# Macaron block with routed experts: the table of tiles calculated in four placed pieces on VectorE in place of one

## The diff under test

The 35 steps of `table_cols` keep their order, their operations and their waits on each other, but are placed as four pieces: `count_big` (steps 1 to 9), `pick_big` (10 to 16), `count_rest` (17 to 25) and `table_cols` (26 to 35). The plan's length for them goes from 7.5 for the whole to 3.0, 2.4, 3.2 and 3.6. Other VectorE pieces may be placed between them; `weights` of the next stage's first routing must now follow `count_rest`, and `count_big` the `turn_tab` of the stage before.

```diff
@@ -123,7 +123,7 @@
                  silu=0.62, yev=0.62, xta_hi=1.2, gelu=2.0, absolute=1.05, exp=2.1, ln=2.1, gate_gelu=1.9, ot=1.6),
         POOL=dict(rootR=1.7, rootA=1.7, scatter=5.1, gather=5.1),
         DVE=dict(small_lo=0.6, w_lo=0.69, group_p=0.5, stats=1.85, xs_lo=1.25, scores=0.8, groups=1.85, experts=2.3,
-                 slots=1.5, weights=2.2, table_cols=7.5, table=0.3, prod=0.7, shared_sum=0.7, combine=3.3,
+                 slots=1.5, weights=2.2, count_big=3.0, pick_big=2.4, count_rest=3.2, table_cols=3.6, table=0.3, prod=0.7, shared_sum=0.7, combine=3.3,
                  statsA=1.85, xta_lo=1.4, add_bias=1.4, gate_bias=0.7, finish=1.25,
                  dense_weights=1.6, dense_sum=1.1, kv_mask=0.45, mix=3.0, gate_out=1.45, residual=1.4))
     MOVES = dict(wload=0.8, load=1.6, store=1.6, zero_rows=5.5, xload=3.2, ystore=0.85, scatter=1.7, gather=1.7)
@@ -242,7 +242,10 @@
             self.route_pieces(r)
         for q in range(len(self.stage)):
             last = self.stage[q]["routings"][-1]
-            piece("table_cols", q, ("weights", last))
+            piece("count_big", q, ("weights", last), *[("turn_tab", q - 1)] * (q > 0))
+            piece("pick_big", q, ("count_big", q))
+            piece("count_rest", q, ("pick_big", q))
+            piece("table_cols", q, ("count_rest", q))
             piece("turn_tab", q, ("table_cols", q))
             piece("table", q, ("turn_tab", q))
         for p in range(RING_P):
@@ -287,7 +290,7 @@
         q = self.stage_of(r)
         new = q > 0 and r == self.stage[q]["routings"][0]
         piece("slots", r, ("rank", r), *[("table_cols", q - 1)] * new)
-        piece("weights", r, ("slots", r))
+        piece("weights", r, ("slots", r), *[("count_rest", q - 1)] * new)
         for t in range(TT):
             piece("scatter", (r, t), ("slots", r), *[("next", "scatter", (r, t - 1) if t else (SPARSE[sparse_before(r) - 1], TT - 1))] * (was or t > 0))
         piece("store", ("R", r), ("shared_sum", (r, 1)))
@@ -1641,67 +1644,75 @@
                     out=dense_comb[:, DENSE.index(r)], in0=slots[:], scalar=ROUTE_SCALE * HALF * INV_W,
                     in1=wrec[:].unsqueeze(2).broadcast_to([P, TT, E]), op0=ALU.mult, op1=ALU.mult))
 
-            def table_cols(q):
+            def table_link(q, k, ins):
+                ins.then_inc(table_step, 1)
+                dve.wait_ge(table_step, TABLE_STEPS * q + k)
+
+            def count(q, k, steps, out):
+                table_link(q, k, dve.tensor_tensor(fills, held[:].unsqueeze(2).broadcast_to([P, E, E]),
+                                                   steps[:].unsqueeze(1).broadcast_to([P, E, E]), ALU.is_gt))
+                table_link(q, k + 1, dve.tensor_reduce(out[:], fills, AX_X, ALU.add))
+
+            def sum_up(q, k, counts, out):
+                table_link(q, k, dve.tensor_tensor(fills, counts[:].unsqueeze(1).broadcast_to([P, E, E]), upto[:], ALU.mult))
+                table_link(q, k + 1, dve.tensor_reduce(out[:], fills, AX_X, ALU.add))
+
+            def pick(q, k, ends, number, first, out):
+                table_link(q, k, dve.tensor_scalar(ended[:], ends[:], number[:, 0:1], None, ALU.is_le))
+                table_link(q, k + 1, dve.tensor_reduce(out[:, 0:1], ended[:], AX_X, ALU.add))
+                table_link(q, k + 2, dve.tensor_scalar(of_tile[:], expert[:], out[:, 0:1], None, ALU.is_equal))
+                table_link(q, k + 3, dve.tensor_tensor(of_tile[:], of_tile[:], first[:], ALU.mult))
+                table_link(q, k + 4, dve.tensor_reduce(out[:, 1:2], of_tile[:], AX_X, ALU.add))
+
+            def count_big(q):
                 region = float(stage[q]["region"])
...
                 dve.wait_ge(route_step, routed_before(last_route[q] + 1))
                 if q:
                     dve.wait_ge(tab_turned, q)
+                table_link(q, 1, dve.tensor_scalar(held[:], expert[:], region, SLOT + 1.0, ALU.mult, ALU.add))
+                table_link(q, 2, dve.tensor_tensor(held[:], base[:], held[:], ALU.subtract))
                 n_big = float(stage[q]["big"])
...
-                link(1, dve.tensor_scalar(held[:], expert[:], region, SLOT + 1.0, ALU.mult, ALU.add))
-                link(2, dve.tensor_tensor(held[:], base[:], held[:], ALU.subtract))
-                count(3, big_steps, big_of)
-                sum_up(5, big_of, upto_big)
-                link(7, dve.tensor_tensor(ahead_big[:], upto_big[:], big_of[:], ALU.subtract))
+                count(q, 3, big_steps, big_of)
+                sum_up(q, 5, big_of, upto_big)
+                table_link(q, 7, dve.tensor_tensor(ahead_big[:], upto_big[:], big_of[:], ALU.subtract))
                 dve.scalar_tensor_tensor(out=first_row[:], in0=ahead_big[:], scalar=float(BIG), in1=base[:], op0=ALU.mult, op1=ALU.add)
-                link(8, dve.tensor_scalar(used_big[:], upto_big[:], n_big, None, ALU.min))
-                link(9, dve.tensor_scalar(ahead_big[:], ahead_big[:], n_big, None, ALU.min))
-                pick(10, upto_big, tile_no, first_row, t_big)
-                link(15, dve.tensor_tensor(used_big[:], used_big[:], ahead_big[:], ALU.subtract))
+                table_link(q, 8, dve.tensor_scalar(used_big[:], upto_big[:], n_big, None, ALU.min))
+                table_link(q, 9, dve.tensor_scalar(ahead_big[:], ahead_big[:], n_big, None, ALU.min))
+
+            def pick_big(q):
+                pick(q, 10, upto_big, tile_no, first_row, t_big)
+                table_link(q, 15, dve.tensor_tensor(used_big[:], used_big[:], ahead_big[:], ALU.subtract))
                 dve.scalar_tensor_tensor(out=rest_base[:], in0=used_big[:], scalar=-float(BIG), in1=base[:], op0=ALU.mult, op1=ALU.add)
-                link(16, dve.scalar_tensor_tensor(out=held[:], in0=used_big[:], scalar=-float(BIG), in1=held[:], op0=ALU.mult, op1=ALU.add))
-                count(17, slot_steps, n_of)
-                link(19, dve.tensor_scalar(held[:], held[:], -float(E * SLOT), None, ALU.add))
-                count(20, slot_steps, n_more)
-                link(22, dve.tensor_tensor(n_of[:], n_of[:], n_more[:], ALU.add))
-                sum_up(23, n_of, upto_n)
+                table_link(q, 16, dve.scalar_tensor_tensor(out=held[:], in0=used_big[:], scalar=-float(BIG), in1=held[:],
+                                                           op0=ALU.mult, op1=ALU.add))
+
+            def count_rest(q):
+                n_big = float(stage[q]["big"])
+                count(q, 17, slot_steps, n_of)
+                table_link(q, 19, dve.tensor_scalar(held[:], held[:], -float(E * SLOT), None, ALU.add))
+                count(q, 20, slot_steps, n_more)
+                table_link(q, 22, dve.tensor_tensor(n_of[:], n_of[:], n_more[:], ALU.add))
+                sum_up(q, 23, n_of, upto_n)
                 dve.tensor_scalar(t_big[:, 1:2], t_big[:, 1:2], big_row[:, 0:1], -1.0 - BIG, ALU.add, ALU.add)
                 dve.tensor_scalar(small_no[:], tile_no[:], -n_big, None, ALU.add)
                 dve.tensor_scalar(is_small[:], tile_no[:], n_big, None, ALU.is_ge)
-                link(25, dve.scalar_tensor_tensor(out=first_row[:], in0=upto_n[:], scalar=-float(SLOT), in1=rest_base[:],
-                                                  op0=ALU.mult, op1=ALU.add))
-                pick(26, upto_n, small_no, first_row, t_small)
+                table_link(q, 25, dve.scalar_tensor_tensor(out=first_row[:], in0=upto_n[:], scalar=-float(SLOT), in1=rest_base[:],
+                                                           op0=ALU.mult, op1=ALU.add))
+
+            def table_cols(q):
+                region, n_big = float(stage[q]["region"]), float(stage[q]["big"])
+                pick(q, 26, upto_n, small_no, first_row, t_small)
                 dve.tensor_scalar(live[:], ended[:, E - 1:E], -1.0, 1.0, ALU.mult, ALU.add)
                 dve.tensor_scalar(dead_row[:], small_no[:], upto_n[:, E - 1:E], region, ALU.subtract, ALU.mult)
                 dve.tensor_scalar(t_small[:, 0:1], t_small[:, 0:1], float(E - 1), None, ALU.min)
...
+                table_link(q, 31, dve.tensor_scalar(t_small[:, 1:2], t_small[:, 1:2], tile_row[:, 0:1], -1.0 - SLOT * n_big,
+                                                    ALU.add, ALU.add))
...
+                table_link(q, TABLE_STEPS, dve.scalar_tensor_tensor(out=t_cols[:], in0=t_small[:], scalar=is_small[:, 0:1],
+                                                                    in1=t_big[:], op0=ALU.mult, op1=ALU.add))
 
             def table(q):
                 dve.wait_ge(tab_turned, q + 1)
@@ -1821,7 +1832,7 @@
 
             plan.walk(dict(small_lo=small_lo, w_lo=w_lo, group_p=group_p, stats=stats, statsA=statsA, xs_lo=xs_lo, xta_lo=xta_lo,
                            scores=scores_, groups=groups_, experts=experts_, slots=slots_, weights=weights_, dense_weights=dense_weights, dense_sum=dense_sum,
-                           table_cols=table_cols, table=table, prod=prod, shared_sum=shared_sum, combine=combine,
```

(15 more changed lines are left out.)

## What the kernel has to compute

```python
def _moe_forward(x, ...):                      # T tokens, E = 16 experts, K = 4, I_MOE = 128, 2 shared
    tidx, tw = _route(x, router_weight, e_bias)      # group-limited top 4 of sigmoid scores
    h = _silu(einsum('th,eih->tei', x, gate_w)) * einsum('th,eih->tei', x, up_w)
    yo = einsum('tei,ehi->teh', h, down_w)
    combine = zeros((T, E)).at[arange(T)[:, None], tidx].add(tw)
    return einsum('te,teh->th', combine, yo) + _mlp(x, sh_gate_w, sh_up_w, sh_down_w)

x = x + 0.5 * ffn(_layernorm(x))
x = x + attn(_layernorm(x))       # q, k = softplus(gelu(x w1) w2); out = q (k^T v), normalised, gated, projected
x = x + 0.5 * ffn(_layernorm(x))
```

## Baseline

| | before |
|---|---|
| time, median of 3 | 1850.71 us (1846.12 to 1855.8) |
| profiled execution: time / span | 1853.54 us / 1851.5 us |
| mean granted TensorE clock | 0.965 of full speed |
| TensorE matmuls busy | 1655.5 us (89%) |
| VectorE busy | 1102.1 us (60%) |
| ScalarE busy | 898.8 us (49%) |
| GpSimd busy | 1046.0 us (56%) |
| chain that ended last | PE 45%, POOL 18%, DVE 13%, issue 10%, SPq 7%, DMA 7% |

### One profiled run, no edit

One profiled execution on the slowest core, in us unless ns is written; L12 is line 12 of the kernel. 1 busy time (PEld: TensorE's weight loads), 2 busy tenths in 40 slices (PEclk: granted clock), 3 DMA queues, 4 the chain that ended last, 5 costly groups with the idle time before them and its releaser, 6 DMA issues.

```text
span 1851.5 us, 39992 instructions
## 1 busy us (share of the span) xinstructions
PE 1655.5 (89%) x12493; PEld 1263.5 (68%) x12493; DVE 1102.1 (60%) x3414; ACT 898.8 (49%) x1381; POOL 1046.0 (56%) x1186
## 2 busy tenths in 40 slices
PE   5757998989899998998999999969999969889999
PEld 4435776767677767876777787747777747767655
DVE  4866467754653575555456555565566576653776
ACT  5322543426376655654656566536556545432111
POOL 2477776777661476525073473454765767750670
PEclk9978999989999999999999999989999989999999
DMA  9537998999764777767595794556988949897350
GB/s 299 195 129 201 249 260 212 246 239 227 214 176 116 179 188 199 176 164 189 132 204 140 167 228 97 150 125 148 228 204 199 223 135 228 217 235 194 112 169 25
DMA packets 502896, 343.39 MB, mean 185 GB/s; under 512 B 333591, under 2 KB 471982, under 8 KB 502702
## 3 DMA queue, kind: packets, MB, share of 16 engines
q1 hardware_dynamic: 456434, 214.92, 48.0%
q0 software_dynamic: 46080, 125.89, 24.5%
q10 hardware_dynamic: 188, 0.03, 0.0%
HBM read 96.37 MB, written 168.82 MB: 143 GB/s over the span
## 4 chain that ended last, share of the span: by engine, by line
PE 45%; POOL 18%; DVE 13%; issue 10%; SPq 7%; DMA 7%; ACT 1%; DVEq 0%; POOLq 0%; ACTq 0%
POOL xd L1468 9%; POOL yg L1482 8%; PE bank L1132 7%; PE bank L985 6%; PE bank L987 5%; PE bank L986 5%; PE bank L1185 5%; SPq L959 4%; DVE xb L1753 3%; DMA yg<-yd,idx 3%; PE bank L1136 3%; PE bank L1075 2%; PE bank L1076 2%; PE bank L1080 2%; PE bank L1147 2%
## 5 line engine op out<-in xcount | busy, mean ns | idle before, releaser
L1468 POOL DMA_INDIRECT xd<-xs,idx x480 | 485.8, 1012 | 435.9 <-DVE picked L1622 179.9
L1482 POOL DMA_INDIRECT yg<-yd,idx x480 | 475.9, 991 | 204.4 <-issue 141.5
L985 PE MATMUL bank<-xtp,gu_hi 128*128 128x128 f16 (+1 forms) x1728 | 373.8, 241 | 27.6 <-DMA xtp<-xd 11.1
L986 PE MATMUL bank<-xtp,gu_hi 128*128 128x128 f16 (+1 forms) x1728 | 372.5, 240 | 0.0
L987 PE MATMUL bank<-xtp,gu_lo 128*128 128x128 f16 (+1 forms) x1728 | 371.8, 240 | 0.0
L1337 ACT ACTIVATE ybuf<-bank 128x512 f32<-128x512 f32 x288 | 171.5, 596 | 365.8 <-PE bank L1132 344.3
L1132 PE MATMUL bank<-dn,h 128*128 x1152 | 305.0, 388 | 14.0 <-DVE h L1714 8.3
L1714 DVE SCALAR_TENSOR_TENSOR h<-bank,h 128x512 f32<-128x512 f32 x240 | 165.5, 690 | 239.9 <-PE bank L987 164.0
L1330 ACT ACTIVATE h<-bank 128x512 f32<-128x512 f32 x240 | 142.0, 596 | 293.0 <-PE bank L1080 164.5
L1753 DVE SCALAR_TENSOR_TENSOR xb<-yg,comb,xb 128x256 f32<-128x256 f32 x480 | 195.4, 479 | 91.1 <-DMA yg<-yd,idx 90.7
L1132 PEld LDWEIGHTS bank<-dn,h 128*128 128x128 f32 x1152 | 203.9, 191 | 52.5 <-issue 25.3
(11 more groups left out here) (240 smaller groups left out, 2786.9 us busy)
## 6 DMA issues: line engine op xcount, KB each, us to landing
yd<-ybuf SPq DMA_DIRECT2D x144, 256.0 KB
yd<-ybuf SPq DMA_DIRECT2D x288, 128.0 KB
xr<-xb SPq DMA_DIRECT2D x30, 512.0 KB, 4.9
xb<-xr SPq DMA_DIRECT2D x30, 512.0 KB, 5.2
xb<-in_attn_x_dram SPq DMA_DIRECT2D x16, 512.0 KB, 5.4
out_dram<-xb SPq DMA_DIRECT2D x16, 512.0 KB, 3.0
xd<-xs,idx POOLq DMA_INDIRECT x480
yg<-yd,idx POOLq DMA_INDIRECT x480
```

Of the source, the lines that this page charges most:

```text
L985: pe.matmul(out_ap, a_hi, b_hi, start=(i == 0), stop=False)
L986: pe.matmul(out_ap, a_hi, b_lo, start=False, stop=False)
L1468: pool.indirect_dma_start(out=xd[buffer_of[q]][:, :], out_offset=bass.IndirectOffsetOnAxis(ap=idx[:, r % SEQS, t, k:k + 1], axis=0), in_=x ...
L1482: pool.indirect_dma_start(out=yg[:, half, t % 2, j].bitcast(U32), out_offset=None, in_=yd[buffer_of[q]][:, :], in_offset=bass.IndirectOffs ...
```

## Measured

Change in run time: -1.5%.

| | before | after |
|---|---|---|
| time, median of 4 | 1853.26 us (1846.12 to 1860.37) | 1826.33 us (1820.06 to 1830.36) |
| ratio to before, 95% interval | | 0.9852 [0.9802, 0.9901] |
| profiled execution: time / span | 1853.54 / 1851.5 us | 1825.63 / 1823.6 us |
| TensorE idle in the span | 1851.5 - 1655.5 = 196.0 us | 1823.6 - 1651.3 = 172.3 us |

A forecast was written before the change was run, and what follows sets the result against it. The prediction took TensorE to bound most of the kernel, its matmuls busy 89% of the span. Of 37 us of waits filled, half given back left about 18 us net: 1850.7 - 18 = about 1833 us, range 1805 to 1864 us.

The forecast's parts named there:

- the length in the plan: At the six tables: 12.2 in place of 7.5 puts the turn later in TensorE's order and other matmuls ahead of it.
- The second reason given: Between the table's pieces: products or sums that free TensorE's banks may run there, in place of after all 35 steps.
- three quarters of 48.7 us filled, 37 us: TensorE's six waits before the turn of the columns, 48.7 us: three quarters filled with other work, 37 us.
- half of it given back: After the filled waits: later waits, tables ending six times about 2 us later and a reshuffled order leave about 18 us net.
- The rival, that the new order would fit worse: Every engine from the first table on: worse-fitting gathers and stage changes lose some 35 us, giving 1868 us; slower, chance 0.18.

## Afterwards

### Why the prediction was right

The forecast was 1833 us within 1805 to 1864, faster with a chance of 0.61; 1826.33 us was measured, 26.9 us less than before where 18 us were forecast. The direction and the place were right, the forecast size was two thirds of the measured one, and one of the two reasons given was wrong.

**Main cause.** Before, VectorE computed each table in one go of 11.0 us, and TensorE, whose gate, up and down products need VectorE's products and sums every few us, had nothing left to do: in the 25 us behind each of the six table starts, 150 us in all, it was idle for 57.8 us. Cut into four pieces, the table lets products, sums and attention pieces run between, and TensorE is idle for 33.1 us there, 24.7 us less. Over four plans with one piece this idle time was 52.1 to 62.8 us, over four plans with four pieces 29.1 to 40.0 us, and the kernels with pieces took 1.4 to 2.1% less time than their partners with one. With the pieces put back to back and everything else kept in the new order, the kernel took 1841.10 us and the gain fell from 1.5% to 0.6%.

**The step that failed: the length in the plan.** The prediction said that the table's length of 7.5 in the plan, where it takes 11.0 us, let TensorE reach the turn of the columns too early, and that a true length would put other matmuls ahead of it. With the length alone set to 12.2 the kernel took 1849.78 us, ratio 0.9999, and the wait for the columns was 51.6 us. With four pieces whose lengths added up to the wrong 7.5 it took 1809.54 us, ratio 0.9801. In the changed kernel's order the first five turns do stand later, by 3 to 20 of TensorE's pieces, but it is the cut and not the length that put them there: with the length alone none did. A late turn only has worth if there is work for the time before it, and the block on VectorE is what withholds that work: put back in one go with the turn left late, it kept TensorE waiting 13.5 us for a product at the fifth table, where before it had waited 12.8 us at the turn. The second reason given, that products and sums which free TensorE's banks run between the pieces, was the right one.

**The term "three quarters of 48.7 us filled, 37 us".** Too large as a count of work: 24.7 us in the windows. The 48.7 us that TensorE waited for the columns were the name of a stall that is not tied to the turn. With the old order kept, the table cut into it and the turn moved later, the wait at the turn fell to 9.1 us and the time stayed at 0.9979 of before: TensorE was still idle for 52.7 us of the windows, in place of 57.8, at other instructions. In the changed kernel too, the down products wait 39.0 us for VectorE's product `h` where they waited 23.2 us.

**The term "half of it given back".** The sign was right: the 25 us behind each window have 12.7 us more idle time than before. One part of this term was too small: the tables were to end six times about 2 us later, 12 us; they end 24.3 us later in all (66.3 us before from first to last instruction, 90.7 us after), and their copied rows 36.4 us. What that cost is not the same everywhere. At the third table the columns are turned 32.5 us after its start where it was 11.0, and TensorE is idle for less than 1 us in the 50 us from that start. What the prediction did not have are 11.7 us less idle in the rest of the span and 4.2 us less busy time. So the nearness of the sum is in part luck: the two terms that it had come to 24.7 - 12.7 = 12.0 us, and 15.9 of the 27.9 us between the profiled spans are from elsewhere. TensorE's granted clock in the windows rose, from 0.66, 0.93, 0.86, 0.86, 0.70 and 0.64 of full speed to 0.80, 1.00, 1.00, 1.00, 0.72 and 0.80; at full speed it is 2.4 GHz, and the parts below 1 are stretches at 1.2 GHz during and after the stall. At the first table before, TensorE ran nothing from 108.3 to 121.4 us; the granted clock is 1.00 up to 112 us, 0.50 from 114 to 130 us and 1.00 again from 132 us. That it falls after idle time and comes back with work is also how the Trainium skill, "TensorE: Matmul & The Clock Gate", "What's actually happening", describes the two states; the trace agrees. That the 4.2 us less busy time are from the clock was not isolated; the ten kernels' busy times, of the same 12493 matmuls, lie between 1644.5 and 1663.7 us.

**The rival, that the new order would fit worse.** Orders do scatter. With one piece, three further plans, two of which changed a length by 0.05 or less, gave 0.9932, 0.9999 and 1.0086 of before, 1835.83 to 1872.29 us. The loss of 35 us that the prediction feared from it did not come in any plan with pieces: their four times are 1809.54 to 1827.08 us, all below all four with one piece. The scatter is large enough that the measured 1.5% of one pair, taken alone, could have been half luck.

**Open.** Of the 1.5%, the free places carry 0.9% with the new order held, but only 0.2%, not clear of zero, when cut into the old order. With the pieces back to back TensorE is idle for 193.7 us of the span, nearly the 196.0 us of before; of the 12.5 us that this kernel's profiled span is shorter than that of before, 10.2 are busy time, which no run explains. That the orders of ScalarE, GpSimd and the queues must fit the pieces as well is a likely reason (in the old order ScalarE did 44.14 us of work in the windows, in the changed kernel 58.11 us), but the places of that cut were chosen by hand, and no run tells these two apart.

### What to carry to other kernels

In a kernel with a static order over several engines, look for the longest piece on an engine that others feed from, even if that engine is busy for 60% of the span only: it sets how long the busiest engine can run dry, and to cut it counts for more than to plan it with its true length. Measure a stall by the idle time in a window around it, not by the wait that bears its name, since the wait moves when the order does, and count the idle time of the whole span beside it, since idle time moves out of the window too. And when a planner re-sorts everything after a small edit, compare several plans with and without the edit: here a length changed by 0.02 to 0.05 moved the time by 0.7 to 0.9% on its own.

### What the runs showed of the hardware

The table has little arithmetic: most of its instructions on 128x16 take 0.16 to 0.18 us (a `TENSOR_SCALAR` that reads a scalar from a tile 0.23 us, in the first table once 0.42 us) and those on 128x256, sixteen times as much, 0.42 to 0.46 us. An estimate from these rows: the ten large ones cost some 0.25 us each over a small one, 2.5 us of the 11.0, and the rest is mostly what each of the 43 short instructions in the chain costs whatever its size. The Trainium skill, "VectorE: DVE Perf Modes", in "The TRN2 errata — SBUF-src ops pay a fixed extra latency per instruction", gives (N + 151) / 0.96 ns for an fp32 `tensor_tensor`; an estimate by it is 174 ns for 16 elements and 424 ns for 256, and the trace agrees with both: most of the `TENSOR_TENSOR`s on these sizes took 174 to 177 ns and 424 to 426 ns, one 461 ns. Cut into pieces, the same instructions took the same time, VectorE's busy time being 1102.1 us before and 1101.1 us after: four places in the order cost nothing that shows.
